# An expert layer at the end of a graph kernel: results stored by place and gathered back, in two lists of choices

**Trace summary.** One profiled execution on the slowest core, in us unless ns is written; L12 is line 12 of the kernel. 1 busy time (PEld: TensorE's weight loads), 2 busy tenths in 40 slices (PEclk: granted clock), 3 DMA queues, 4 the chain that ended last, 5 costly groups with the idle time before them and its releaser, 6 DMA issues.

```text
span 2222.8 us, 22491 instructions
## 1 busy us (share of the span) xinstructions
PE 1470.9 (66%) x6268; PEld 969.5 (44%) x6268; DVE 1228.0 (55%) x2839; ACT 577.7 (26%) x1685; POOL 1326.8 (60%) x1333
## 2 busy tenths in 40 slices
PE   5665367677777776579999645555566566666772
PEld 3332245445555554357774323323333333365661
DVE  6999556687777776474532133333443334483335
ACT  0786110145555552132323200000000000042320
POOL 0887556666666666668868365655566666405651
PEclk9899689989999998779999867777766666757996
DMA  4111233334433433202005632222233333212227
GB/s 83 16 33 20 76 81 93 88 98 115 117 99 102 103 95 87 68 1 57 2 7 143 208 97 81 85 81 85 77 85 88 91 94 88 66 56 82 85 81 194
DMA packets 105430, 183.77 MB, mean 83 GB/s; under 512 B 31189, under 2 KB 69544, under 8 KB 105181
## 3 DMA queue, kind: packets, MB, share of 16 engines
q0 software_dynamic: 56384, 134.58, 23.2%
q1 hardware_dynamic: 47617, 45.20, 7.5%
q10 hardware_dynamic: 1308, 2.56, 0.5%
HBM read 151.60 MB, written 30.38 MB: 82 GB/s over the span
## 4 chain that ended last, share of the span: by engine, by line
PE 38%; DVE 32%; another core or an unknown queue 14%; issue 11%; DVEq 2%; DMA 2%; ACT 1%; POOL 0%; SPq 0%; ACTq 0%; POOLq 0%
PE ps L955 18%; DVE acc L946 6%; DVE hot_c L655 5%; DVE gath L994 4%; PE ps L1397 4%; PE ps L1346 3%; DVE hot L938 3%; PE ps L1361 3%; DVE hot_c L658 3%; DVE hot_r L646 2%; PE ps L1786 2%; PE ps L1797 2%; DMA wide<-y_nodes 1%; DVEq L349 1%
## 5 line engine op out<-in xcount | busy, mean ns | idle before, releaser
L955 PE MATMUL ps<-gath,hot 128*125 128x260 f32 (+1 forms) x1808 | 643.0, 499 | 457.2 <-issue 146.7
L955 PEld LDWEIGHTS ps<-gath,hot 128*125 128x125 f32 x1808 | 378.1, 235 | 678.3 <-issue 432.3
L914 POOL DMA_INDIRECT gath<-h_tab,index_a x464 | 443.4, 956 | 262.9 <-issue 123.2
L946 DVE TENSOR_TENSOR acc<-acc,ps 125x257 f32 (+1 forms) x672 | 284.7, 424 | 564.0 <-remote 242.5
L914 POOL DMA_INDIRECT gath<-y_tab,index_b x440 | 416.1, 946 | 289.1 <-issue 125.0
L687 PE MATMUL ps<-hot_c,pay 125*128 125x440 f16 (+1 forms) x901 | 197.8, 373 | 65.7 <-ACT pay L676 50.6
L742 POOL DMA_INDIRECT slot_tab_b<-sent_word_b,sent_to_b x136 | 165.0, 1213 | 36.3 <-issue 36.3
L732 POOL DMA_INDIRECT slot_tab<-sent_word,sent_to x102 | 130.2, 1277 | 82.6 <-DVE sent_to L494 51.8
L676 ACT ACTIVATE pay<-hot_r,plan_b 125x128 f16<-125x128 f16 x578 | 172.0, 386 | 0.0
L687 PEld LDWEIGHTS ps<-hot_c,pay 125*128 125x128 f16 x901 | 89.8, 103 | 169.3 <-ACT pay L676 62.9
L1015 ACT CAST hot_t<-ps 125x512 bf16<-125x512 f32 x116 | 63.2, 588 | 356.1 <-remote 228.3
(11 more groups left out here) (366 smaller groups left out, 2003.0 us busy)
## 6 DMA issues: line engine op xcount, KB each, us to landing
y_tab<-ybuf SPq DMA_DIRECT2D x25, 448.0 KB
gath<-h_tab,index_a POOLq DMA_INDIRECT x464
gath<-y_tab,index_b POOLq DMA_INDIRECT x440
h_tab<-hbuf SPq DMA_DIRECT2D x25, 113.8 KB
xa<-in_x SPq DMA_DIRECT2D x1, 2800.0 KB
xa<-in_x SPq DMA_DIRECT2D x5, 560.0 KB
xn_tab<-acc SPq DMA_DIRECT2D x25, 112.0 KB
out<-xa SPq DMA_DIRECT2D x5, 560.0 KB
```

What stands on the lines that cost most here:

```text
L914: p.indirect_dma_start(gath[:, ring(k) + s, 0:width], None, table, bass.IndirectOffsetOnAxis(ap=index[g][:, col:col + 1], axis=0)).then_in ...
L946: v.tensor_tensor(at, at, ps[0:NP, 4 + q % 2, 0:width], ALU.add).then_inc(added[g], 1)
L955: ins = t.matmul(ps[0:NP, 4 + q % 2, 0:width], hot[:, s, :], gath[:, s, 0:width], start=(e == 0), stop=(e == n - 1))
```

**Starting point.**

| what | us |
|---|---|
| median of 3 runs | 2222.44 |
| the profiled execution's own time | 2225.11 |
| its span | 2222.8 |
| first row gather of the expert layer starts | 2004.23 |
| last expert result added on VectorE, end | 2180.22 |

**Computes.**

```python
# tokens: layernorm of x, 3125 x 256; 8 experts, each with 256x256 w1 and w2
logits = tokens @ router_w.T
probs = softmax(logits)
rw, re = top_k(probs, 2)
rw = rw / maximum(rw.sum(-1, keepdims=True), 1e-12)
combine = zeros((N, 8)).at[arange(N)[:, None], re].set(rw)
out = tokens
for e in range(8):
    h = gelu(tokens @ w1[e] + b1[e], approximate=False)
    out = out + combine[:, e:e+1] * (h @ w2[e] + b2[e])
x = x + out
```

**Change tried.** The choices are split in two lists: 33 columns of choices (the first choice of all 25 tiles of nodes and the second choice of tiles 0 to 7), and 17 columns (the second choice of tiles 8 to 24). Each list is padded by itself, so the list of 33 has 40 tiles and that of 17 has 24, 64 in all. The list of nodes of the second is made while the first is worked on. The sync engine's queue stores each result tile by its place, in order, with a plain store; GpSimd gathers rows only. From the gather of tile 59 on, GpSimd also starts one gather of results back behind each row gather, 50 in all, over 128 partitions; ScalarE weighs each into PSUM and VectorE adds it to `xa`, the first 12 during the last expert tiles. The output leaves tile by tile in 50 stores. The weights of the choices are worked out between expert steps, and the normed rows are stored in 10 stores, not 50.

```diff
@@ -80,15 +80,25 @@
 CHOICE = ((7, 24), (7, 17), (7, 10), (7, 3), (3, 0))
 
 CHOICE_AT = ((1, "up", 2), (1, "up", 6), (2, "up", 1), (2, "up", 4), (2, "up", 7), (2, "down", 1), (2, "down", 3), (3, "up", 2))
-MOE_TILES = (2 * N + EXP * 127) // 128
-MOE_BODY = 14
-MOE_HALF = MOE_BODY // 2
+
+
+EARLY = 8
+PARTS = ((0, NT + EARLY), (NT + EARLY, 2 * NT))
+LISTS = tuple((NP * (hi - lo) + EXP * 127) // 128 for lo, hi in PARTS)
+STARTS = (0, LISTS[0])
+MOE_TILES = sum(LISTS)
+MOE_BODY = 16
 MOE_TURNS = MOE_TILES // MOE_BODY
+Y_BODY = 8
+
+BACK = [(k, t) for t in range(EARLY) for k in range(2)] + [(0, t) for t in range(EARLY, NT)] + [(1, t) for t in range(EARLY, NT)]
+BACK_FIRST = NT + EARLY
+
+BACK_FROM, WEIGHED_FROM = LISTS[0] + 19, LISTS[0] + 12
 W1B = 2 * D + D + 2
-KTH = 32
 
 assert GROUPS * GRP == COLS and COLS_B <= COLS and SORT_STEPS * SORT_N == EC and PSTEPS * CHAINS == EC
-assert 127 * AWAY < N and MOE_TURNS * MOE_BODY == MOE_TILES and B_END + 8 <= GROUPS
...
-    y_nodes = nc.dram_tensor("y_nodes", [2 * N + MOE_TILES * 128, D], F32, kind="Internal").ap()
+    y_slots = [nc.dram_tensor(f"y_slots_{n}", [LISTS[n] * 128, D], F32, kind="Internal").ap() for n in range(2)]
...
+    y_buf = end.tile("y_buf", [128, Y_BODY, D])
...
+    y_put = sems("y_put", Y_BODY)
...
+        for n, (lo, hi) in enumerate(PARTS):
+            t_eng.wait_ge(er_row, n + 1)
+            for j in range(hi - lo):
+                t_eng.wait_ge(er_hot, lo + j + 1)
+                ins = t_eng.matmul(list_p(n), hot_er[n][:, j, :], hot_ec[n][:, j, :, :].rearrange("p v c -> p (v c)"),
+                                   start=(j == 0), stop=(j == hi - lo - 1))
+            ins.then_inc(nodes_made, 1)
 
     def route_sync(s):
...
-        for t in range(NT):
-            s.wait_ge(x_normed, TURN["moe"] + t + 1)
+        xn_rows = xn_tab.rearrange("(t p) d -> p t d", p=NP)
+        for i in range(SETS):
+            s.wait_ge(x_normed, TURN["moe"] + (i + 1) * U5)
             for lo, hi in SPANS:
-                s.dma_start(xn_tab[t * NP + lo:t * NP + hi, :], acc[lo:hi, t * AW:t * AW + D]).then_inc(rows_stored[t % U5], 16)
+                s.dma_start(xn_rows[lo:hi, set_of(i), :], acc3[lo:hi, set_of(i), 0:D]).then_inc(rows_stored[i], 16)
...
+        for n, (lo, hi) in enumerate(PARTS):
+            ins = v.tensor_reduce(cnt_e[:, :, n], sel[:, :, lo:hi], AX, ALU.add)
+        ins.then_inc(routed, 1)
+
+        v.tensor_tensor_scan(place[:, :, :].rearrange("p e j -> p (e j)"), sel[:, :, :].rearrange("p e j -> p (e j)"),
+                             zeros_e[0:NP, 0:2 * EXP * NT], zeros_e[0:NP, 0:1], ALU.add, ALU.add)
+        v.wait_ge(routed, 1)
...
+        list_columns(v, 0)
+        list_rows(v, 0)
+        list_columns(v, 1)
         v.tensor_tensor(logit[:, :, :], logit_p, b8(s1), ALU.subtract).then_inc(vector_step, vn.up())
-        v.wait_ge(route_made, 1)
-        v.tensor_scalar(tot_e[:, 0:1], ps[0:EXP, 4, 0:1], 1.0 / 128, 127 / 2 / 128, ALU.mult, ALU.add).then_inc(vector_step, vn.up())
-        v.wait_ge(vector_step, vn.n)
-        v.tensor_scalar(tot_e[:, 1:2], tot_e[:, 0:1], BIG, BIG, ALU.add, ALU.subtract).then_inc(vector_step, vn.up())
-        v.wait_ge(vector_step, vn.n)
-        v.tensor_scalar(starts_e[:, :], before[0:EXP, 0:EXP], tot_e[:, 1:2], 128.0, ALU.mult, ALU.mult).then_inc(routed, 1)
+        v.wait_ge(route_made, 4)
+        v.tensor_scalar(tile_e[:, :], ps[0:1, 4, 0:MOE_TILES], float(EXP - 1), None, ALU.min).then_inc(vector_step, vn.up())
+        v.wait_ge(vector_step, vn.n)
+        v.tensor_scalar(at_w1[:, :], tile_e[:, :], float(W1B), None, ALU.mult)
...
-        for k in range(2):
-            v.tensor_tensor(hot_ec[:, k, :, 1, :], iota_r[0:NP, 0:MOE_TILES].unsqueeze(1).to_broadcast([NP, NT, MOE_TILES]),
-                            spread(slot_col[:, k, :], MOE_TILES), ALU.is_equal).then_inc(er_col, 1)
-
-        for k in range(2):
-            for t in range(NT):
-                ins = v.tensor_scalar(hot_er[:, k * NT + t, :], iota_r[0:NP, :], slot_row[:, k, t:t + 1], float(KTH * k + t + 1),
-                                      ALU.is_equal, ALU.mult)
-                if t % U5 == U5 - 1:
...
+    def list_columns(v, n):
+        lo, hi = PARTS[n]
+        v.tensor_tensor(hot_ec[n][:, :, 1, :], iota_r[0:NP, 0:LISTS[n]].unsqueeze(1).to_broadcast([NP, hi - lo, LISTS[n]]),
+                        spread(slot_col[:, lo:hi], LISTS[n]), ALU.is_equal).then_inc(er_col, 1)
+
+
+    def list_rows(v, n):
+        lo, hi = PARTS[n]
+        for j in range(lo, hi):
+            v.tensor_scalar(hot_er[n][:, j - lo, :], iota_r[0:NP, :], slot_row[:, j:j + 1], float(j % NT + 1),
+                            ALU.is_equal, ALU.mult).then_inc(er_hot, 1)
+
+
+    def list_nodes(v, n):
+        m = LISTS[n]
+        v.wait_ge(nodes_made, n + 1)
+        rows, tiles = list_p(n)[:, 0:m], list_p(n)[:, m:2 * m]
+        v.tensor_scalar(held[:, 0:m], tiles, 1.0, None, ALU.max).then_inc(vector_step, vn.up())
+        v.wait_ge(vector_step, vn.n)
+        v.reciprocal(held[:, 0:m], held[:, 0:m]).then_inc(vector_step, vn.up())
+        v.tensor_scalar(away_e[:, 0:m], tiles, 0.0, away[:, 0:1], ALU.is_equal, ALU.mult)
+        v.wait_ge(vector_step, vn.n)
+        v.tensor_tensor(place_f[:, 0:m], rows, held[:, 0:m], ALU.mult).then_inc(vector_step, vn.up())
+        v.wait_ge(vector_step, vn.n)
+        v.tensor_scalar(place_f[:, 0:m], place_f[:, 0:m], BIG, BIG, ALU.add, ALU.subtract).then_inc(vector_step, vn.up())
+        v.wait_ge(vector_step, vn.n)
+        v.scalar_tensor_tensor(node_f[:, 0:m], tiles, float(NP), place_f[:, 0:m], ALU.mult, ALU.add).then_inc(vector_step, vn.up())
+        v.wait_ge(vector_step, vn.n)
+        v.scalar_tensor_tensor(node_i[:, STARTS[n]:STARTS[n] + m], node_f[:, 0:m], -float(NP + 1), away_e[:, 0:m], ALU.add, ALU.max
+                               ).then_inc(moe_ready, 1)
...
+        both = coef[:, :].rearrange("p (k t) -> p k t", k=2)
+        v.tensor_tensor(both, both, s2[:, :].unsqueeze(1).to_broadcast([NP, 2, NT]), ALU.mult).then_inc(back_ready, 1)
...
     def moe_pool(p):
         p.wait_ge(moe_ready, 1)
         for u in range(U5):
-            p.wait_ge(rows_stored[u], STORE * 3 * SETS)
+            p.wait_ge(rows_stored[u], STORE * (2 * SETS + 1))
 
         def gather_x(u):
             if u >= MOE_BODY:
@@ -1750,19 +1783,50 @@
             p.indirect_dma_start(gath[:, u % MOE_BODY, 0:D], None, xn_tab,
                                  bass.IndirectOffsetOnAxis(ap=node_i[:, u:u + 1], axis=0)).then_inc(s_gath[u % MOE_BODY], 16)
 
-        for u in range(MOE_BODY):
+
+        def bring_back(n):
+            k, t = BACK[n]
+            if n == 0:
+                p.wait_ge(back_ready, 1)
+            if n in (0, BACK_FIRST):
+                for j in range(Y_BODY):
+                    p.wait_ge(y_put[j], 16 * ((MOE_TILES if n else LISTS[0]) // Y_BODY))
+            if n >= GRP:
+                p.wait_ge(s_gath[back_slot(n)], slot_filled(back_slot(n), n // GRP - 1))
+            p.indirect_dma_start(back_rows(n, 128), None, y_slots[0 if n < BACK_FIRST else 1],
+                                 bass.IndirectOffsetOnAxis(ap=slot_i[:, k * NT + t:k * NT + t + 1], axis=0)
+                                 ).then_inc(s_gath[back_slot(n)], 16)
+
+        results = iter(range(2 * NT))
+        for u in range(MOE_TILES):
+            if u == LISTS[0]:
+                p.wait_ge(moe_ready, 2)
             gather_x(u)
-        p.wait_ge(moe_ready, 2)
+            if u >= BACK_FROM:
+                bring_back(next(results))
+        for n in results:
+            bring_back(n)
+
+
+    def moe_sync(s):
         for u in range(MOE_TILES):
-            p.wait_ge(y_done, u + 1)
-            p.indirect_dma_start(y_nodes, bass.IndirectOffsetOnAxis(ap=dest_i[:, u:u + 1], axis=0),
-                                 y_buf[:, u % MOE_BODY, :], None).then_inc(y_put[u % MOE_BODY], 16)
-            if u + MOE_BODY < MOE_TILES:
-                gather_x(u + MOE_BODY)
+            n = int(u >= LISTS[0])
+            at = (u - STARTS[n]) * 128
+            s.wait_ge(y_done, u + 1)
+            s.dma_start(y_slots[n][at:at + 128, :], y_buf[:, u % Y_BODY, :]).then_inc(y_put[u % Y_BODY], 16)
+
+    def slot_filled(slot, turn):
+        return 16 * (filled["b"](slot // GRP, slot) + len(range(slot // GRP, GROUPS_B, DEEP)) + turn)
 
     def moe_gathered(u):
-        slot = u % MOE_BODY
-        return 16 * (filled["b"](slot // GRP, slot) + len(range(slot // GRP, GROUPS_B, DEEP)) + u // MOE_BODY)
+        return slot_filled(u % MOE_BODY, u // MOE_BODY)
+
+
+    back_slot = lambda n: MOE_BODY + n % GRP
+
+    def back_rows(n, m):
+        k, t = BACK[n]
+        return (wide[0:m, t * D:(t + 1) * D] if k else acc_all[0:m, t * AW:t * AW + D])
...
+        weights = route_weights(v)
         for step in range(MOE_TILES + 2):
+            if step == 4:
+                list_nodes(v, 1)
+            if step == 6:
```

(181 more changed lines are left out.)

64 lines of the change are left out of this document (22 added, 42 removed).

**After the run.** The edit hardly moved the run time (+0.25%).

The kernel after takes 2227.11 us (median of 23 runs, 2220.66 to 2234.11) where the kernel before takes 2221.11 us in the same comparison. The ratio is 1.0025, with a 95% interval of 1.0014 to 1.0036: slower by a quarter of a per cent, about 5.5 us. The forecast was 2210 us. The profiled execution of the kernel after has a span of 2229.8 us, 7.0 more than before.

What follows compares the result with a forecast made beforehand. It took TensorE to bound the expert steps only at their end, with unexplained stalls before. 2222.4 less 4.5 (routing), plus 0 (steps), less 11.5 (tail) is 2206; new work between steps makes it 2210 us, range 2188 to 2238.

Steps and rivals of the forecast that it cites:

- The routing would end 4 to 5 us earlier.: Routing ahead of the first row gather: fewer operations on the list of nodes start that gather some 4 to 5 us earlier.
- Most expert steps would get faster: Expert steps: the fast stretch has one indirect transfer a tile from GpSimd, and the change makes most steps so.
- lie on no path by themselves: Expert steps: GpSimd gives up 56 scatters, said to lie on no path by themselves.
- the fast end: End of the expert steps before the change: TensorE busy for all of 10 us, about 2 us a tile.
- 2.75 us a tile on average, 176 us for the 64 tiles.: Expert steps: 64 tiles take 176 us, as long as before, the last twenty slowed by the gathers back.
- The stated way to a slower time: Expert steps: stalls stay and gathers back remove the fast end, 205 us, sum about 2236; slower had chance 0.32.
- A tail of 31 us.: Last result to end: 17 gathers, 21 us, plus about 10 us for last stores, landing and add; gains 11 to 12.
- About 4 us for the new work of VectorE and ScalarE between the steps.: Between expert steps: new work of VectorE and ScalarE takes the sum from 2206 to 2210 us.
- Two lists cost 8 more tiles.: Expert steps: padding two lists adds 8 tiles, 25 us at 3.14 us a tile or 16 at 2 us.

**Why the prediction was wrong.**

The forecast was 2210 us, some 12 us faster; the kernel became 5.5 us slower. The main cause is the rhythm of GpSimd's gathers. While it issues the gathers that bring the results back one behind the other, one each 1.25 us (the dense row), TensorE's products are signalled up to 17 us late. In the profile of the kernel after, 8 expert tiles take 57.8 us there, against 2.02 us a tile ahead of it: at that pace they would have taken 16.2, so this costs about 42 us. With the same gathers paced, 15 of them one per tile and the other 35 back to back from the last tiles on, the kernel took 0.9933 of the time of the kernel before, where the change as it stands takes 1.0025. The pacing is worth about 20 us, though the last two tiles then fall into the dense row and take 13.8 us, and though the tail grows from 35.4 to 43.7 us.

Point by point:

- **The routing would end 4 to 5 us earlier.** Right. It gained 4.1 us. Ahead of the first list stand 33 one-hot rows, 5.45 us in all, rather than 50 in 8.21, and one column operation of 1.53 us rather than two that took 3.15.
- **Most expert steps would get faster, since GpSimd issues one indirect transfer a tile and no longer two.** The mechanism was right, and the effect was larger than forecast: in the stretch from the fourth result to the dense row 38 tiles take 2.02 us each, not 2.75. With its scatters alone replaced by plain stores, the kernel before took 0.9863 of its time, about 30 us less, and its 56 tiles took 143.3 us rather than 176.0.
- **The scatters "lie on no path by themselves".** This is how the profile read, and it misled. Nothing waited for them, but with them GpSimd issued 98 transfers in 150.9 us, in rows at 1.3 us. TensorE ran late there, behind the waits that the profile puts down to "remote" on ScalarE and VectorE (42 and 33 us): its semaphores rose a median of 1.1 us after the modelled ends of its products, against 0.01 us in the fast end.
- **2.75 us a tile on average, 176 us for the 64 tiles.** This is the term that failed. It was mis-sized: the steps took 195.2 us, 3.05 each, and these 19 us turn the forecast gain into a loss. The forecast let the gathers of results slow the last twenty tiles somewhat. It did not ask how fast GpSimd would issue them: with nothing to wait for, it issues 33 almost without a pause, the first five in turn with the last five row gathers, and the eight tiles beside them took 7.2 us each. The sum also took the start as it was, and there the 16 row gathers ahead cost about 16 us (28.3 us for the first four tiles before the change, 33.2 after): with these gathers issued as the first tiles went, instead of back to back, the four took 17.1 us.
- **The stated way to a slower time: 64 tiles at 3.2 us, 205 us of steps.** This was near the outcome, 195.2 us. It named the right part, the gathers of results, but thought that they would cost the fast end of the steps. The last 14 tiles ran at full speed (27.3 us), and the loss lay in the eight before them.
- **A tail of 31 us.** It was 35.4. The issue of 17 gathers took from 2196.94 to 2218.7 us as forecast, 21.8 us; what lies around it, the last store's landing, the last gather's landing and the last output stores, took 13.6 us and not 10.
- **About 4 us for the new work of VectorE and ScalarE between the steps.** It showed as nothing in the fast stretch, where TensorE was busy for 76.8 of 76.9 us with part of that work beside it.
- **Two lists cost 8 more tiles.** At the undisturbed pace that is 16 us, more than the gain of the routing and the tail (11.3 us together). The change won by its faster steps, and gave this back in the dense stretch.

That the miss is only 17 us is in part luck: the fast stretch came out 28 us shorter than at the 2.75 us a tile of the forecast, and hid most of the 42 us of the stall.

What rules out the other explanations: with a quarter of the bytes in each gather of results the time was the same (1.0026), and the dense stretch took 56.2 us at 50 GB/s against 57.8 at 105, so it isn't the number of bytes. With paced gathers the same late tiles, with the same loads of weight offsets into registers at tile 48, ran at 2.0 us each, so it isn't their code. It isn't the clock: a result came 5.7 us behind the one before while the granted clock was 1.00, and the fall to 0.50 from 2124 us on makes up only some 7 of the 42 us. VectorE and ScalarE aren't held up: in the tail GpSimd is as dense, and they weigh two results in 1.04 us.

What stays open is which part of TensorE's work waits, for its operands, its code or its signals, and which property of the transfers does it (the writing of their descriptors, or the number of packets). All runs kept 128 rows to a gather; no run had GpSimd busy with other work at the same rate. The Trainium skill, "SBUF — State Buffer", section "SBUF: two separate sides", says that on the engine side only VectorE and GpSimd contend and that TensorE never waits on anyone. That may hold for the ports; the trace here shows TensorE's products signalled up to 17 us late beside a GpSimd that issues without a pause, and for this kernel the measurement decides.

**What to carry to other kernels.**

Indirect transfers that nothing waits for can still set the pace of TensorE, by how densely GpSimd issues them: look at the spacing of the issues in each stretch, and not only at who waits for whom. When a change frees GpSimd to run ahead, pace it by the tiles of the compute, four or at most five transfers for four tiles of 2 us here, or put the row where TensorE has no work. And when "remote" waits on several engines come together, compare the start of the waiting engine with the modelled end of TensorE's products: where they lie far apart, TensorE is late.

**What the runs showed of the hardware.**

- TensorE's steps ran at 2.02 us a tile with one indirect transfer each 1.97 us and at 2.07 with one each 1.64 us. They took 7.2 us with transfers at 1.25 us in a long row. The longer the row, the longer the delays: seven row gathers back to back ahead of the first result left the first four results 2.3 to 2.7 us apart; rows of two to eight, gathers and scatters in turn, left results of the kernel before up to 5.7 us apart; and in the long row of the kernel after the results came 4.2, 1.0, 2.3, 5.7, 12.7 and 26.7 us apart.
- In the kernel after, TensorE's granted clock was still 1.00 (2.4 GHz) while a result already came 5.7 us behind the one before. It was 0.50 (1.2 GHz) from 2124 to 2163 us, with TensorE busy for 9.1 of 39.0 us, and still 0.50 from 2163 to 2167, with TensorE busy for 3.85 of 4.00 us; in the stretch behind that it was 1.00.
- The loads of expert offsets into registers, one instruction on each of three engines, took up to 3.6 us each for 14 values in the kernel before (4 loads on each engine, medians 2.3 to 2.6 us) and 1.0 to 1.3 us for 16 values in the kernel after. In the kernel before with plain stores, where most other stalls are gone, two such places show as gaps of 4.3 to 4.9 us in the row of results. This is read from traces only: the change moved from 14 to 16 values along with everything else, and no run tried it alone.
